# Probability-times-value products of an attention phase issued in four groups instead of seven

### What is the reference?

```python
q = (x @ Wq).reshape(B, T, 2 * H, HD)      # HD = 4, then rope
k = (x @ Wk).reshape(B, T, 2 * KVH, HD)
v = (x @ Wv).reshape(B, T, KVH, 2 * HD)
p = softmax(where(causal, q @ k.T * HD ** -0.5, min))
attn = p1 @ v - lambda_full * (p2 @ v)     # v repeated for the two query heads of a key head
x = layernorm(x + rms_scaled(attn).reshape(B, T, 128) @ Wo)
route = softmax(x @ router_w + router_b)
y = silu(x @ w1[e][:, :512]) * (x @ w1[e][:, 512:]) @ w2[e]   # e = argmax(route)
out = layernorm(x + y * max(route))
```

### Which lines change?

Two tables change. The product that followed slot 6 goes to slot 5, behind the one already there; the one of slot 8 goes to slot 7; the one of slot 0 of the next phase goes to slot 1, ahead of the two there. The groups after slots 3, 5, 7 and 1 then hold one, two, two and three products. Their order and the number of products stay.

```diff
 STEPS = [(0, 1), (2, 3), (3, 2), (4, 5), (5, 4), (6, 7), (7, 6), (8, 8)]
-PV_AT = {3: [0], 5: [1], 6: [2], 7: [3], 8: [4]}
-PV_TAIL_AT = {0: [5], 1: [6, 7]}
+PV_AT = {3: [0], 5: [1, 2], 7: [3, 4]}
+PV_TAIL_AT = {1: [5, 6, 7]}
 NPV = len(STEPS)
```

### What did one profiled run look like?

The page is one execution under the profiler, slowest core; times in us unless marked ns, Lnnn a source line. Parts: engine busy times, 40 slices in busy tenths (PEclk is TensorE's granted clock), DMA queues, the critical chain, the costliest instruction groups (busy, mean ns, idle before and its releaser), DMA issues.

```text
span 691.7 us, 19245 instructions
## 1 busy us (share of the span) xinstructions
PE 602.0 (87%) x6968; PEld 336.4 (49%) x6968; DVE 546.2 (79%) x1318; ACT 432.4 (63%) x903; POOL 415.4 (60%) x618
## 2 busy tenths in 40 slices
PE   4387899899899989989998998998996894999990
PEld 1133344344444444444443444444444783899990
DVE  6498888988998899899799989989654975566660
ACT  1106788787877868777786877888782350443431
POOL 6243355656877676786767677326371377477764
PEclk9568999999999999999999999999998997999995
DMA  3857557555553655555366565543129245355530
GB/s 120 259 192 238 173 167 232 147 186 194 175 180 107 227 166 182 187 176 189 110 207 181 176 209 148 182 124 93 42 92 350 64 133 189 123 184 187 192 118 23
DMA packets 70677, 114.54 MB, mean 166 GB/s; under 512 B 20028, under 2 KB 43068, under 8 KB 70300
## 3 DMA queue, kind: packets, MB, share of 16 engines
q1 hardware_dynamic: 58152, 76.22, 36.4%
q0 software_dynamic: 9168, 34.25, 14.4%
q10 hardware_dynamic: 3264, 2.85, 1.3%
HBM read 69.60 MB, written 47.27 MB: 169 GB/s over the span
## 4 chain that ended last, share of the span: by engine, by line
PE 67%; DVE 12%; DMA 6%; issue 5%; ACT 4%; POOL 3%; SPq 1%; ACTq 0%; POOLq 0%; DVEq 0%
PE bank L712 18%; PE bank L840 11%; PE bank L624 4%; PE bank L852 4%; PE bank L642 4%; PE bank L633 4%; DVE mr L1391 4%; PE bank L669 3%; PE bank L660 3%; ACT work L912 3%; PE bank L749 3%; DMA xr<-x_sorted 2%; PE bank L651 2%; PE bank L720 2%; PE bank L723 2%
## 5 line engine op out<-in xcount | busy, mean ns | idle before, releaser
L1391 DVE TENSOR_REDUCE mr<-bank 128x8 f32<-128x512 f32 x576 | 367.7, 680 | 48.7 <-PE bank L642 32.0
L912 ACT ACTIVATE work<-bank 128x512 f32<-128x512 f32 x576 | 310.1, 600 | 75.7 <-PE bank L669 59.8
L712 PE MATMUL bank<-work,v_aug 128*32 128x512 f32 (+7 forms) x2048 | 172.9, 422 | 0.0
L633 PE MATMUL bank<-rows 64*128 64x128 bf16 (+7 forms) x512 | 142.3, 296 | 0.0
L642 PE MATMUL bank<-rows 64*128 64x384 bf16 (+7 forms) x512 | 142.2, 294 | 0.0
L669 PE MATMUL bank<-qd,kz 64*128 64x384 bf16 (+7 forms) x512 | 137.2, 285 | 0.0
L660 PE MATMUL bank<-qd,kz 64*128 64x128 bf16 (+7 forms) x512 | 136.7, 286 | 0.0
L624 PE MATMUL bank<-bits 64*128 64x128 bf16 x448 | 100.4, 227 | 5.0 <-DVE mr L1391 4.6
L651 PE MATMUL bank<-bits 64*128 64x128 bf16 x448 | 98.4, 225 | 2.5 <-ACT work L912 1.1
L624 PEld LDWEIGHTS bank<-bits 64*128 64x128 bf16 x448 | 41.8, 94 | 115.3 <-DVE mr L1391 98.3
L840 PE MATMUL bank<-xr,rows 128*128 128x256 f32 x368 | 89.0, 398 | 2.1 <-DVE xr L1614 1.6
(11 more groups left out here) (177 smaller groups left out, 1002.0 us busy)
## 6 DMA issues: line engine op xcount, KB each, us to landing
qk_apart<-apart SPq DMA_DIRECT2D x54, 256.0 KB, 3.5
rows<-qk_apart SPq DMA_DIRECT2D x64, 192.0 KB
kz<-qk_apart SPq DMA_DIRECT2D x64, 192.0 KB
qk_parts<-parts SPq DMA_DIRECT2D x90, 128.0 KB, 3.0
qk_apart<-apart POOLq DMA_DIRECT2D x42, 256.0 KB, 4.2
rows<-qk_parts SPq DMA_DIRECT2D x64, 96.0 KB
qd<-qk_parts SPq DMA_DIRECT2D x64, 96.0 KB
x_sorted<-in_c_pad SPq DMA_DIRECT2D x9, 390.0 KB, 5.4
```

Source lines behind the costliest of these rows:

```text
L633: m = pe.matmul(bk[:, 0:wa], qz[lo:lo + L, kv, NB - 1 - i].rearrange("p j l -> p (j l)"), kd[lo:lo + L, kv, 0:wa], start=False, stop=True, ...
L712: m = pe.matmul(pv_b[32 * t:32 * t + 32, L * kb:T], v_aug[:, vb, kv + v, kb, :], cols, start=kb == 0, stop=True, skip_group_check=True)
L912: nc.scalar.activation(prob[:, pos, r, :], st_b[no % ST_RING][:, :], ACT.Exp, scale=HD ** -0.5).then_inc(s_sfree, 1)
L1391: V.tensor_reduce(mr[:, s % 2, u % 2, i, i:i + NB], nat_b[no % NAT_RING][:, :].rearrange("p (n t) -> p n t", t=L), AX.X, ALU.max)\
```

### What were the times without the change?

| | |
|---|---|
| time, median of 3 runs | 694.18 us (694.1 to 695.75) |
| time of the profiled execution | 693.99 us |
| its span | 691.7 us |
| PE busy, over the span | 602.0 us (87%) |
| DVE, ACT, POOL busy, over the span | 546.2, 432.4, 415.4 us |
| first start and last end of a pv product | 61.1, 519.6 us |
| stretch 300 to 350 us: PE, DVE, ACT busy | 47.34, 44.87, 38.53 us of 50 |
| pv products: records, PE busy | 2048, 172.9 us |
| DVE row maxima: records, one of them | 576, 680 ns |
| ACT exponentials: records, one of them | 576, 600 ns |

### What did the forecast say?

TensorE and VectorE were taken to share the limit. 96 groups fewer at 0.24 us save 23 us of TensorE, some 19 after leads that stay; half, about 9, gives 685 us, 676 to 695 in 8 cases of 10.

### Did it help?

Change in run time: +1.1%.

The changed kernel is slower: 703.97 us, median of 10 runs (697.35 to 705.97), against 695.25 us for the kernel before, median of 10 (691.81 to 699.33). The medians are 8.7 us apart. The ratio over all these runs is 1.0107, with a 95% interval of 1.0071 to 1.0142, which is 5 to 10 us. The profiled execution after took 700.15 us with a span of 698.2 us, 6.5 us more than the span of 691.7 before.

A forecast was written before the change was run, and what follows sets the result against it.

The forecast's parts named there:

- A pv product costs 1.67 ns a column, and a group about 0.24 us besides.: On TensorE, pv takes 1.67 ns a column plus about 0.24 us a group; 96 groups fewer save 23 us.
- Where other products follow slots 6 and 8, only the lead of 0.10 us stays.: After slots 6 and 8, 0.10 us stays in about 1.25 places a phase, leaving some 19 us saved.
- Half of the 19 us of TensorE time comes through.: Over the whole kernel, about 9 of some 19 us saved on TensorE shortens the time.
- No new wait outweighs it, since a group of three is 1.4 us and the ring holds four maxima of 0.68.: At the group of three, 1.4 us for 768 columns stays below 4 x 0.68 us of VectorE's maxima.
- The strongest way to the other side: rings full in the bare slots, engines waiting behind the longer groups, 702 us.: TensorE meets full rings, then VectorE and ScalarE wait, 0.5 us a phase beyond the saving: 702 us; slower had 0.14.

### Why was the prediction wrong?

The prediction was 685 us, 676 to 695, with 0.73 on faster; the kernel took 703.97 us against 695.25.

**Main cause.** A phase has nine slots of two units. In a unit TensorE fills a bank of a ring of four with scores for VectorE and one of a ring of three for ScalarE; the products of probabilities and values (pv) need no such bank. The products of the tail, which used to be one after slot 0 and two after slot 1, now form a group of three after slot 1. With that part of the change alone the kernel took 703.82 us against 696.68 (ratio 1.0102), the whole loss; with the other part alone, 697.79 (1.0005). In slots 0 and 1 TensorE now makes four units of scores in a row, at 0.26 us a unit, while ScalarE needs 0.48 us for one and VectorE 0.60. So it stands at full banks ahead of the group, in phase 17 for 0.49 us at ScalarE's ring, and then works on the group for 1.44 us (279.94 to 281.38), in which ScalarE and VectorE run dry for 0.50 us each. Over 28 phases slots 0 and 1 went from 80.6 to 91.2 us; 1.3 us of that is one group at the lower granted clock.

With exponentials of half the columns in both kernels the loss was gone: 690.08 us with the change, 691.22 without. That shows that ScalarE's pace is needed for the loss as a whole, not that all the standing is at its ring. Phases come in four kinds, by the other products that follow their slots. In two kinds slots 0 and 1 grew by 3.5 us with whole exponentials and by nothing with half; there the cause is ScalarE's ring in the main. In the other two they grew by 7.1 and still by 6.8, and there TensorE stands at VectorE's ring too; with half exponentials slots 2 to 8 made up for it. The share of VectorE's ring is read from the traces; no run with quicker maxima tested it.

Point by point:

- *A pv product costs 1.67 ns a column, and a group about 0.24 us besides.* Right where scores follow, as a cost of TensorE. A group of two products with 512 columns took 1.00 us in the changed kernel (from its start at 320.26 to the next at 321.26), which is 0.86 + 0.14, and the three with 768 columns 1.44 us (1.28 + 0.14 = 1.42). The Trainium skill, "TensorEngine Tiling (Array Packing)", Key Properties, says that a change of the tiling mode drains TensorE; the trace agrees, with the 0.14 us between products of 128x32 tiles and scores of 64x128 tiles.
- *Where other products follow slots 6 and 8, only the lead of 0.10 us stays.* Too much was credited. Ahead of a projection, which uses tiles of 128x32 like pv, there was no 0.14 us to save. Rows of the kernel before:

```profile
328.84 0.32 PE L712 MATMUL bank<-work,v_aug 128*32 128x64 f32 x8
328.97 0.61 PE L720 MATMUL bank<-xr,wq_s 128*32 128x256 f32 x8
```

  64 columns take 0.13 us here, and 64 x 1.67 ns is 0.11. So almost nothing is saved of that group's 0.24 us, since the projection needs the lead in any case. There are 18 such places in the kernel before, some 2 us of the 19.
- *Half of the 19 us of TensorE time comes through.* This is the first step that failed; by itself it explains a time that stays, not a slower kernel. It took the time that TensorE is free as time that moves the end, by the share of phases in which VectorE waits for it. But the pv products were also what TensorE did while its banks were full. With them gone from slots 6 and 8, slot 6 fell from 0.90 to 0.56 us in half of the phases, and slot 7 behind it rose from 1.44 to 1.99, by 0.55 us, of which its 128 more columns explain 0.21. The rest is standing at ScalarE's ring: in phase 18 the scores for ScalarE of slot 7's second unit start 0.33 us behind those for VectorE (305.51 and 305.18). With these doubled groups alone, and the tail as before, slots 5 to 8 gave back 1.3 us of some 13.
- *No new wait outweighs it, since a group of three is 1.4 us and the ring holds four maxima of 0.68.* This is the second step that failed, and it turned the sign. It asked only whether VectorE would run dry, and took its ring as full: in phase 17 VectorE waited for 0.50 us where it had waited for 0.23. It left ScalarE out, which shares the limit: with exponentials of half the columns and no other change the kernel before took 691.22 us against 696.49. Its ring has three banks at 0.48 us, so 1.4 us at the most, and when the group starts part of it has been worked off. And it put nothing on the standing of TensorE at both rings ahead of the group. That the length matters by itself was seen when the group of three was put after slot 0 instead: TensorE stood less ahead of it (slots 0 and 1 took 77.4 us in 28 phases), ScalarE ran dry for 0.84 us in phase 17, slots 2 to 4 rose from 156.6 to 179.9 us, and the kernel took 711.72 us.
- *The strongest way to the other side: rings full in the bare slots, engines waiting behind the longer groups, 702 us.* That is what happened, with 703.97 us, but a slower kernel was given 0.14. That 702 came so near is in part luck: it does not follow from the 0.5 us a phase more than is saved that was named with it, which is 16 us in 32 phases and would give 710. Measured were 0.3 us a phase (9.4 us in 28 phases).

The Trainium skill, "TensorEngine Tiling (Array Packing)", PSUM Bottleneck, warns that taking results out of PSUM (the memory of the banks) may limit a TensorE that tiling has made faster. The trace agrees: with two score products side by side a unit takes TensorE 0.26 us (278.35 to 278.61), and ScalarE's exponential of it 0.48.

The copy of the finished bank, before which ScalarE shows 18 us of new waits, is not the cause but where the dry time is booked: with the copy moved behind the exponentials of slot 2, slots 0 and 1 took 90.2 us instead of 91.2 (89.9 without the lower clock). That kernel as a whole took 725.43 us, because the next product then waited for the copy.

### What carries over to other kernels?

Work that needs no fresh bank is worth more between score products than its own duration, because it fills the time in which the rings are full; before gathering such work to save switches, compare the stretch that it leaves bare, and the length of the new group, with what the smallest ring holds, for every reader of a ring. A busy share of 95% on TensorE (47.34 of 50 us here) does not say that TensorE is the limit: read the distances from start to start of the products that open a unit. And a saving that is sure on one engine is to be carried through the slot that follows it before it is counted.

### What was not expected of the hardware?

Leaving a group of column-tiled products cost 0.14 us where the next product was tiled in another way; between pv and a projection with the same tiles it was 0.02 to 0.03 us in all 18 places of the kernel before (0.13 us for 64 columns).

The granted clock fell in some phases. In the changed kernel TensorE had waited for 1.47 us for POOL and then 0.40 us for VectorE, and the group that started at 316.10 took 1.87 us, to 317.97, for 512 columns that take 1.00 elsewhere. Busy time in the two stretches (PE, PEld, DVE, ACT, POOL, then the clock, DMA share, GB/s):

```profile
316.00:318.50 2.50, 2.50 (x18) 0.57 (x18) 2.41 (x7) 0.60 (x1) 0.73 (x3) 0.50 0.63 171
320.00:322.00 2.00, 2.00 (x39) 1.13 (x36) 2.00 (x7) 1.45 (x5) 1.61 (x5) 1.00 0.37 113
```

The clock of 0.50 is the lower of the two levels, 1.2 GHz. From phase 3 to phase 30 the clock was at that level in three stretches before (phases 7, 15 and 23) and in five after (phases 3, 15, 19, 23 and 27), 3.4 us each. All but one begin in slots 2 and 3 of one kind of phase, whose seven phases took 39.9 us there before and 39.8 after, so these add nothing to the loss between the two traces. The one in phase 3, where TensorE had waited for 2.93 us for a DMA, lies on the group of three and cost 1.3 us; the run with the tail of the change alone had none there and was as slow.
